# Attention loop one step deeper: scores a step ahead, P times V a step later

### What does this kernel compute?

```python
def qdq(x):
    s = jnp.maximum(jnp.max(jnp.abs(x), axis=-1, keepdims=True) / 127.0, 1e-08)
    return jnp.clip(jnp.round(x / s), -127.0, 127.0) * s
q = qdq(x) @ qdq(wq).T + bq                    # x: (16, 64, 512), after a layer norm
k, v = jnp.split(cond @ wkv.T + bkv, 2, axis=-1)   # cond: (16, 256, 512)
attn = softmax(einsum('bnhd,bmhd->bhnm', q, k) / sqrt(32))
o = einsum('bhnm,bmhd->bnhd', attn, v)
out = qdq(o) @ qdq(wp).T + bp                  # added to x
```

### What does the change do?

TensorE computes the scores of u + 1 in step u, everywhere; P times V of step u - 2 stands in step u, in front of the key and value projections. ScalarE's exponentials and VectorE's maxima run one step ahead to match. Of the output chain, most parts move one step later (normalise to g == 2, scale to step 3, first and second part of the rounding to step 4, codes to step 5, the transpose and projection on TensorE to steps 6 and 7, the scaling of the product and the residual to step 0 of the next tile); the x scale and the query stay in step 4. The loop has one step more.

```diff
--- before.py
+++ after.py
@@ -321,7 +321,7 @@
     FIRST, OTHERS = slice(0, 2), slice(2, T)
 
     WP_CODE, WP_TURN, SPREAD = ((2, 3), (4, 5), (6, 7), (8, 8)), (4, 6, 8, 9), 5
-    END = U + 2
+    END = U + 3
 
     def outputs_scale(t):
 
@@ -568,7 +568,8 @@
                 if 1 <= g < 3:
                     turn_q(g + 1)
             spread(0, ps_pt[:].rearrange("p c i n -> p (c i n)"))
-            for u in range(END):
+            scores(0)
+            for u in range(U + 2):
                 b, g, t, step = u // G, u % G, u // 8, u % 8
                 if 1 <= u <= U:
 
@@ -581,29 +582,24 @@
                         for i in range(2):
                             ins = pe.transpose(ps_pt[:, c, i], probs[:, (u - 1) % 3, i, c * P:(c + 1) * P], ident[:])
                     ins.then_inc(s_pt, 1)
-                if U - G < u < U - 1:
+                if u + 1 < U:
                     scores(u + 1)
-                if u < U:
-                    if u <= U - G:
-                        scores(u)
-                    if u == U - G:
-                        scores(u + 1)
-                    if b + 1 < B:
-                        project_k(b + 1, g)
-                        project_v(b + 1, g // 2, g % 2)
-                if 1 <= u <= U:
-
-                    b1, g1 = (u - 1) // G, (u - 1) % G
-                    pe.wait_ge(s_ptc, u)
+                if u >= 2:
+
+                    b1, g1 = (u - 2) // G, (u - 2) % G
+                    pe.wait_ge(s_ptc, u - 1)
                     pe.wait_ge(s_vsb, 2 * b1 + 2)
                     if g1 == 0 and b1 >= 2:
                         pe.wait_ge(s_on, b1 - 1)
                     for i in range(2):
                         w = slice(g1 * P + i * N, g1 * P + (i + 1) * N)
                         for c in range(2):
-                            ins = pe.matmul(ps_o[b1 % 2][:, w], pT[:, (u - 1) % 2, c, i * P:(i + 1) * P],
+                            ins = pe.matmul(ps_o[b1 % 2][:, w], pT[:, u % 2, c, i * P:(i + 1) * P],
                                             v_sb[:, b1 % 2, c, w], start=(c == 0), stop=(c == 1))
                     ins.then_inc(s_pv, 1)
+                if u < U and b + 1 < B:
+                    project_k(b + 1, g)
+                    project_v(b + 1, g // 2, g % 2)
 
 
                 if u == SPREAD:
@@ -628,13 +624,13 @@
                     else:
                         pe.wait_ge(s_tpc, KC + n)
                     turn_weight(KC + n, m_bf)
-                if 1 <= t <= T and step == 5:
+                if 1 <= t <= T and step == 6:
                     if t + 1 < T:
                         pe.wait_ge(s_qt, t + 2)
                     else:
                         pe.wait_ge(s_wpt, t - 1)
                     turn_outputs(t - 1, ps_m)
-                if 1 <= t <= T and step == 6:
+                if 1 <= t <= T and step == 7:
                     project_outputs(t - 1, ps_m)
 
         @block.scalar
@@ -719,6 +715,16 @@
             root_scalar(ve[:, OTHERS], rs0[:, OTHERS])
             act.wait_ge(s_bc, 1)
             nc.scalar.activation(sign_bc[:], ps_pt[:].rearrange("p c i n -> p (c i n)"), ACT.Copy).then_inc(s_bcc, 1)
+            def exponentials(v):
+                act.wait_ge(s_max, v + 1)
+                if v >= 3:
+                    act.wait_ge(s_pt, v - 2)
+                for i in range(2):
+                    at = 2 * (v % G) + i
+                    nc.scalar.activation(probs[:, v % 3, i], ps_s[v % 2][:, i], ACT.Exp, bias=nmax[:, v % 2, i:i + 1],
+                                         accum_out=sums[:, v // 8 % 2, v // G % 2, at:at + 1]).then_inc(s_exp, 1)
+
+            exponentials(0)
             for u in range(U):
                 b, g, t, step = u // G, u % G, u // 8, u % 8
                 if step == 3 and t + 1 < T:
@@ -729,12 +735,8 @@
                 if u - 1 == SPREAD:
                     act.wait_ge(s_bc, 2)
                     nc.scalar.activation(sw_bc[:], ps_m[:], ACT.Copy).then_inc(s_bcc, 1)
-                act.wait_ge(s_max, u + 1)
-                if u >= 3:
-                    act.wait_ge(s_pt, u - 2)
-                for i in range(2):
-                    nc.scalar.activation(probs[:, u % 3, i], ps_s[u % 2][:, i], ACT.Exp, bias=nmax[:, u % 2, i:i + 1],
-                                         accum_out=sums[:, t % 2, b % 2, 2 * g + i:2 * g + i + 1]).then_inc(s_exp, 1)
+                if u + 1 < U:
+                    exponentials(u + 1)
                 if b + 1 < B:
                     key_hi(b + 1, g)
                     if g % 2:
@@ -752,7 +754,7 @@
                         act.wait_ge(s_kt, U)
                         act.wait_ge(s_vps, 2 * B)
                     nc.scalar.activation(qw_h[:, g], qw_raw[:, g], ACT.Copy).then_inc(s_qwh, 1)
-                if u == U - 8:
+                if u == U - 7:
                     norm_estimates(EARLY)
 
         @block.vector
@@ -892,27 +894,25 @@
             for t in range(5, T):
                 row_stats(t)
             x_means(OTHERS)
+            maximum(0)
             for u in range(END):
                 b, g, t, step = u // G, u % G, u // 8, u % 8
-                if u <= U - G or u >= U:
-                    turned_weights(u)
-                    maximum(u)
-                else:
-                    maximum(u)
-                    turned_weights(u)
+                turned_weights(u)
+                maximum(u + 1)
 
                 p = t - 1
                 quantising = 1 <= t <= T
                 steps = outputs_steps()
-                if quantising and step == 3:
+                if quantising and step == 4:
                     steps[0]()
                     steps[1]()
                 if step == 4 and t + 1 < T:
                     query(t + 1)
-                if quantising and step == 6:
+                if quantising and step == 7:
                     outputs_turned(p, ps_m)
-                if quantising and step == 7:
-                    outputs_projected(p, ps_m)
+                if t >= 2 and step == 0:
+                    outputs_projected(t - 2, ps_m)
+                    residual(t - 2)
                 if b + 1 < B:
                     key_lo(b + 1, g)
 
@@ -932,7 +932,7 @@
                     if u == last:
                         for i in range(3, 7):
                             go[i]()
-                if u > 4 and g == 1 and b <= B:
+                if u > 4 and g == 2 and b <= B:
 
                     bb = (b - 1) % 2
                     v.wait_ge(s_pv, G * b)
@@ -946,30 +946,28 @@
                         dve.mark(ins)
                     v.wait_ge(dve.sem, dve.n)
                     v.engine_nop().then_inc(s_on, 1)
-                if t >= 2 and step == 0:
+                if t >= 2 and step == 1:
                     v.wait_ge(s_x1, t - 1)
                     row_stats(t - 2)
                 if u == U:
                     v.wait_ge(s_qwh, KC)
                     v.tensor_tensor(qw_l[:, KC - 1], qw_raw[:, KC - 1], f32(qw_h[:, KC - 1]),
                                     ALU.subtract).then_inc(s_qwl_last, 1)
-                if u == U - 8:
+                if u == U - 7:
                     norm_args(EARLY, RMS_EPS)
-                if u == U - 7:
+                if u == U - 6:
                     norm_roots(EARLY)
-                if quantising and step == 2:
+                if quantising and step == 3:
                     outputs_scale(p)
-                if quantising and step == 3:
+                if quantising and step == 4:
                     steps[2]()
                     steps[3]()
                     steps[4]()
-                if quantising and step == 4:
+                if quantising and step == 5:
                     steps[5]()
                     outputs_codes(p)
                 if step == 4 and t + 2 < T:
                     x_scale(t + 2)
-                if quantising and step == 7:
-                    residual(p)
     pa.close()
```

### What does the profiler show before the change?

One profiled execution on the slowest core, in us unless ns is written; L12 is line 12 of the kernel. 1 busy time (PEld: TensorE's weight loads), 2 busy tenths in 40 slices (PEclk: granted clock), 3 DMA queues, 4 the chain that ended last, 5 costly groups with the idle time before them and its releaser, 6 DMA issues. The chain is left out here.

```text
span 900.9 us, 11474 instructions
## 1 busy us (share of the span) xinstructions
PE 737.9 (82%) x4169; PEld 628.7 (70%) x4169; DVE 637.4 (71%) x1057; ACT 306.4 (34%) x710; POOL 412.3 (46%) x302
## 2 busy tenths in 40 slices
PE   0075888898989898999778898899999999999330
PEld 0064777797979897999656676688888788888220
DVE  7978777758685848675768998743443589664877
ACT  2124343444444443453513345322222233211111
POOL 4624364575757566632413334343344345344104
PEclk9998999999999899999869998999999999999655
DMA  8011000040000000000030001323322322300002
GB/s 310 0 69 49 1 24 25 24 162 26 25 25 24 24 25 24 1 2 1 1 140 1 1 1 63 106 71 105 105 73 103 105 70 104 107 1 0 1 0 94
DMA packets 10648, 47.15 MB, mean 52 GB/s; under 512 B 1824, under 2 KB 2144, under 8 KB 9952
## 3 DMA queue, kind: packets, MB, share of 16 engines
q1 hardware_dynamic: 10592, 46.42, 14.6%
HBM read 44.31 MB, written 2.10 MB: 52 GB/s over the span
## 5 line engine op out<-in xcount | busy, mean ns | idle before, releaser
L1051 POOL TENSOR_TENSOR parts<-raw,parts 128x1536 fp32r<-128x1536 f32 x32 | 114.7, 3585 | 145.8 <-ACT parts L1047 145.8
L736 ACT ACTIVATE probs<-ps_s,nmax 128x256 f32<-128x256 f32 x128 | 59.5, 469 | 179.2 <-DVE nmax L856 179.0
L145 PE MATMUL ps_qkv<-yT_h,parts 128*128 128x512 f32 x256 | 102.9, 402 | 3.7 <-PEq L1126 3.3
L146 PE MATMUL ps_qkv<-yT_l,parts 128*128 128x512 f32 x256 | 102.4, 400 | 0.0
L147 PE MATMUL ps_qkv<-yT_h,parts 128*128 128x512 f32 x256 | 102.3, 400 | 0.0
L604 PEld LDWEIGHTS ps_o<-v_sb,pT 128*128 128x128 f32 x512 | 69.4, 202 | 39.0 <-DVE pT L848 35.3
L604 PE MATMUL ps_o<-v_sb,pT 128*128 128x64 f32 x512 | 70.2, 283 | 28.0 <-DVE pT L848 28.0
L1452 DVE TENSOR_TENSOR hid<-ps_qkv,gate 128x512 f32<-128x512 f32 x32 | 22.1, 690 | 98.7 <-PE ps_qkv L147 96.2
L762 DVE SCALAR_TENSOR_TENSOR k_l<-ps_k,bk,k_h 128x256 fp32r<-128x256 f32 x64 | 31.0, 484 | 74.1 <-ACT k_h L653 74.0
L444 POOL TENSOR_TENSOR qd_l<-q_f,qd_h 32x256 fp32r<-32x256 f32 x56 | 42.6, 761 | 81.4 <-ACT qd_h L675 78.2
L145 PE MATMUL ps_k<-parts 128*128 128x256 f32 x256 | 75.1, 293 | 0.2
(11 more groups left out here) (322 smaller groups left out, 2062.3 us busy)
## 6 DMA issues: line engine op xcount, KB each, us to landing
raw<-in_wffn SPq DMA_DIRECT2D x32, 768.0 KB, 4.3
c_raw<-in_ctxT SPq DMA_DIRECT2D x16, 512.0 KB, 3.3
raw<-in_wqkvT SPq DMA_DIRECT2D x1, 3072.0 KB, 11.5
raw<-in_wkvT SPq DMA_DIRECT2D x1, 2048.0 KB, 9.8
out<-raw SPq DMA_DIRECT2D x8, 256.0 KB, 2.2
x_sb<-in_x SPq DMA_DIRECT2D x1, 1536.0 KB, 14.6
raw<-in_wq SPq DMA_DIRECT2D x1, 1024.0 KB, 6.4
raw<-in_wp SPq DMA_DIRECT2D x1, 1024.0 KB, 4.7
```

Of the source, the lines that this page charges most:

```text
L145: nc.tensor.matmul(out_ap, ll, rh, start=start, stop=False)
L146: nc.tensor.matmul(out_ap, lh, rl, start=False, stop=False)
L736: nc.scalar.activation(probs[:, u % 3, i], ps_s[u % 2][:, i], ACT.Exp, bias=nmax[:, u % 2, i:i + 1], accum_out=sums[:, t % 2, b % 2, 2 * g ...
L1051: nc.gpsimd.tensor_tensor(f_l[:, n % NR], f_raw[:, n % NR], f32(f_h[:, n % NR]), ALU.subtract).then_inc(s_fl, 1)
```

### What were the times without the change?

| what | us |
|---|---|
| median time | 904.37 |
| span of the profiled execution | 900.9 |
| TensorE busy over the span | 737.9 (82%) |
| VectorE busy over the span | 637.4 (71%) |
| 60 to 150 us: TensorE, VectorE busy, of 90 us | 67.1, 72.3 |
| 150 to 400 us: TensorE, VectorE busy, of 250 us | 235.4, 175.4 |
| 420 to 460 us: TensorE, VectorE busy, of 40 us | 28.7, 31.3 |
| quiet loop step, from one low key part (328.86) to the next (333.68) | 4.82 |
| one q_t from ps_m on VectorE (L770) | 0.68 |

### What happened to the run time?

New time over old: 1.0052, so slower.

The changed kernel takes 907.83 us (median of 4 runs, 907.69 to 908.12) against 903.76 us (4 runs, 901.30 to 906.12) of the kernel before: 0.5% slower, ratio 1.0052 with a 95% interval of 1.0029 to 1.0075. On another chip it was timed again, unchanged: 910.33 against 902.64 us, ratio 1.0093 (1.0060 to 1.0127).

A forecast was written before the change was run, and what follows sets the result against it. TensorE was taken as the bound between 150 and 400 us, busy 235.4 of 250. Longer waits over five tiles add 4 to 11 us, the last batch about 3, the first tile may win 1 or 2: 912 us, range 902 to 920.

The forecast's parts named there:

- the deeper loop can't win TensorE's waits back: Between 150 and 400 us, slack against a late VectorE hardly grows; only the 3.7 us wait for the exponentials goes.
- a longer wait in each tile: TensorE's wait for VectorE grows to 4 to 5.5 us a tile from 2.8 to 3.2, adding 4 to 11 over five.
- the wait would move from P times V to the next transposes: P transposed keeps one PSUM bank, so the 10.9 us copy wait moves ahead of the transposes, behind the same projections.
- 16.4 us from the low key part of step 3 to the end of the copy: VectorE's summed work there, perhaps 15 us with less GpSimd disturbance, against 11.7 on TensorE: a wait of 3 to 5.
- The 0.9 us more for the high key part: In each tile the high key part stands behind the later exponentials, adding about 0.9 us to TensorE's wait.
- the last batch would lose about 3 us: Without projections VectorE sets the pace there; roundings and remainders moved into it add about 3 us.
- the first tile might win 1 or 2 us: The first tile, bound by VectorE with the weight codes, may win 1 or 2 us.
- The strongest way to the other side: The extra step of slack absorbs VectorE's burst, waits for copy and exponentials nearly vanish: 893 us; chance of faster 0.16.
- the waits, 2.8 us a tile, are the most that can be given back: Between 150 and 400 us TensorE stands still 14.6 us, 2.8 a tile of eight steps: a deeper pipeline's most.

### Why was the prediction right in its side and high in its size?

The forecast was 912 us (902 to 920) and a slower kernel; it came out slower, at 907.83 against 903.76 us. That the deeper loop can't win TensorE's waits back held. The reason given for the largest part of the loss, a longer wait in each tile, did not: the waits stayed the same in sum. The loss came from the end of the loop, which was foreseen, and from the start and the quiet steps, which were not. That the time landed in the range is in part luck.

The main cause of the outcome: the deeper loop takes no waiting away from TensorE. The waits come from VectorE, which is busy without a break with the output chain and the x scale in steps 2 to 4 and copies P transposed too late, and P transposed has one PSUM bank. Between 150 and 400 us TensorE waited 14.6 us before (10.9 for the copy of P transposed, 3.7 for exponentials) and 13.8 us after, now all for the copy, ahead of the transposes. That the x scale in step 4 sets them was shown from both sides: with the x scale moved from step 4 to step 6 and nothing else, the changed kernel fell to 892.10 us and the kernel before to 881.07 us. What in the x scale does it is not separated: in step 4 one of its operations was held beside a GpSimd operation, for 1.59 us in the changed kernel and 2.04 us in the kernel before, and in step 6 it took 0.16 us. Such holding makes up 2.9 us ahead of the changed kernel's wait of 2.9 us, and 1.9 us ahead of the wait of 2.0 us before; an estimate from these durations is that without it almost nothing of either wait would be left. No run moved the GpSimd operation alone. With nothing won, the costs of the new order are left, 0.84 us at the start of the loop and 4.4 us in its steps and its end: the loop ends 5.2 us later, and the stage behind it takes as long as before (446.4 against 446.5 us).

Point by point:

- That the wait would move from P times V to the next transposes, with the same slack: right. It is the only wait left in that window. With the chain left on its old steps and only the attention work moved, the wait behind the x scale was 2.0 us, as before the change.
- That it would grow to 4 to 5.5 us a tile and add 4 to 11 us over five tiles: wrong. This is the term of the sum that was missized, and the largest. It set 16.4 us from the low key part of step 3 to the end of the copy, against 11.7 us of TensorE's work. Measured were 14.2 and 11.45 us, a wait of 2.9 us once a tile, as much in sum as what it replaced (13.8 against 14.6 us). Most of the difference is that durations were carried over from instructions that had run beside GpSimd: two rounding steps of 1.37 and 1.66 us before took 0.43 and 0.75 us in their new place. The 0.9 us more for the high key part was not seen as a wait in that window. A tile did become 0.3 us longer, but not by waiting.
- That the last batch would lose about 3 us: right in kind, 2.05 us measured, and 1.3 us on a second chip. One rounding operation there took 2.35 us instead of 0.41, while GpSimd split the next weights. Moving the chain alone, with the attention work as before, lost 8.5 us by the end of the loop, all of it there; two such operations took 2.35 and 3.55 us and account for 5.1 us of it.
- That the first tile might win 1 or 2 us: wrong. At step 8 the changed kernel was 1.4 us behind. 0.84 us of it come at the very start: ScalarE now does the exponentials of steps 0 and 1 ahead of the first high key part, so the first low key part came at 82.67 and not 81.83 us.
- Not foreseen: a quiet step, in which TensorE alone sets the pace, takes 4.87 us instead of 4.82. The first key matmuls behind P times V cost it, 1.52 us for the keys against 1.43. With P times V put ahead of the scores the step stayed at 4.87 to 4.88 us, so the runs don't say what in the order of the groups costs it. It is part of the 2.3 us that the 59 steps lost.
- The strongest way to the other side, that a step more of slack would absorb VectorE's pile (893 us): it didn't. With the x scale in step 6, in both kernels, the deeper loop was still slower, 42.93 against 42.32 us for a tile.
- That the waits, 2.8 us a tile, are the most that can be given back: as a bound for one tile it is too low. Moving the x scale gave back 4.0 us a tile in the kernel before.

Half of the change alone is no better: with only the attention work moved and the chain on its old steps the loop also ended 5.3 us late.

What stays open, beside the share of GpSimd's holding in the waits: why the gains of the x scale's move (4.0 us a tile before the change, 3.7 after) exceed the waits that went: 14.6 us in 250 us, or 2.7 a tile, became 3.6 us, or 0.6 a tile, before the change, and 13.8 us, or 2.6, became 5.2 us, or 0.9, after it. The granted clock explains a part: after the wait of 2 us behind the x scale, TensorE of before ran 7.5 us at 0.54 of full speed, and without that wait the clock stood at 1.00 in every stretch of 50 us between 200 and 400 us. The rest was not separated.

### What carries over to other kernels?

In this kernel a software pipeline made one step deeper did not hide a shortage of one engine over several steps. Before deepening, follow the releaser of the wait upward on its own engine: if that engine had no idle time for longer than a step, look there first for operations that took much longer than elsewhere, and spread its work; here one moved line took 21.6 us off the kernel before, and the deeper loop was slower with that line moved and without. And when work is moved, don't carry over a duration that was stretched by a neighbour: see what the shortest one for that shape is, and look for what will run beside it in the new place.

### What did the runs show of the hardware?

A VectorE operation with SBUF operands can be held for as long as a GpSimd operation runs, and a start a microsecond apart decides it. Behind the loop, in the first steps of the FFN, the same float32 subtraction (hid_l) on VectorE and the same subtraction of 128x1536 on GpSimd met like this in the changed kernel, VectorE first and then GpSimd:

```profile
582.77 0.69 DVE L1456 TENSOR_TENSOR hid_l<-hid,hid_h 128x512 fp32r<-128x512 f32 x1
583.38 0.68 DVE L1073 TENSOR_TENSOR yT_l<-ps_y,yT_h 128x512 fp32r<-128x512 f32 x1
```

```profile
583.68 3.50 POOL L1049 TENSOR_TENSOR parts<-raw,parts 128x1536 fp32r<-128x1536 f32 x1 [1.23 <-ACT parts L1045]
```

and like this in the one with only the attention work moved:

```profile
582.77 3.85 DVE L1457 TENSOR_TENSOR hid_l<-hid,hid_h 128x512 fp32r<-128x512 f32 x1
586.54 0.68 DVE L1074 TENSOR_TENSOR yT_l<-ps_y,yT_h 128x512 fp32r<-128x512 f32 x1
```

```profile
582.65 3.42 POOL L1050 TENSOR_TENSOR parts<-raw,parts 128x1536 fp32r<-128x1536 f32 x1 [0.20 <-ACT parts L1046]
```

GpSimd began 0.12 us ahead of VectorE there, and 0.91 us behind it in the other. VectorE's operation took 3.85 us instead of 0.69, TensorE waited 4.5 us for what came next (0.3 us in the other), and all of the program behind the loop took 451.1 instead of 446.4 us. All four traces with a 4.5 to 4.7 us wait at this place have 450.7 to 451.7 us behind the loop, all four without it 446.4 to 446.8 us. In the changed kernel on the second chip VectorE began only 0.01 us ahead of GpSimd and took its 0.69 us; there the GpSimd operation took 4.03 us instead of 3.50. In the kernel with only the attention work moved the ten runs fall in two groups, 905.3 to 906.9 and 912.3 to 912.9 us; that this race makes them is likely, but only one run of it has a trace.

The Trainium skill, page "SBUF — State Buffer", section "SBUF: two separate sides", has it that VectorE and GpSimd share one pair of SBUF ports as an exclusive lock: whichever starts first keeps it for the whole instruction, and of VectorE's operations those with two SBUF inputs or in a two-port mode need it. By that rule, the trace agrees: hid_l with two SBUF inputs was held, and in these traces the copies of P transposed out of PSUM stay at 0.65 to 0.69 us wherever they fall.

TensorE's granted clock fell after its waits for VectorE: in the kernel before 1.00 ahead of the wait of 2.0 us behind the x scale, then 0.54, near its lower level of 1.2 GHz, from 310.5 to 318.0 us, and 1.00 again. In the changed kernel, after a longer wait of 2.9 us, it was low (0.52) for 3.5 us only, from 313.5 to 317.0 us. And behind an equal wait of 2.0 us that ended at 218.9 us the kernel before kept 1.00 up to 226 us. So the length of the wait alone does not tell in these traces what it costs.
